# A graph layer with quantile sums: class sums moved from GpSimd to TensorE, and waits and orders changed around the gathers

**Trace summary.** How to read it: one execution, slowest core, us unless ns; L and a number is a source line. 1 busy time by engine, 2 the same in 40 slices (tenths; PEclk the granted TensorE clock), 3 DMA queues, 4 the chain that set the end, 5 groups by cost and what they waited for, 6 DMA issues and landing times.

```text
span 113.6 us, 4103 instructions; the slowest of 8 cores (110.5 to 113.6 us)
## 1 busy us (share of the span) xinstructions
PE 84.4 (74%) x1714; PEld 70.0 (62%) x1714; DVE 80.3 (71%) x307; ACT 57.7 (51%) x147; POOL 21.5 (19%) x76
## 2 busy tenths in 40 slices
PE   0000999949989839999999608999999998987500
PEld 0000323535769739999999508978999965985400
DVE  1592199899639999999999999999419998000410
ACT  5044688218569902467999996022859435002000
POOL 7991891600000000000537500000000000000000
PEclk9999999999999999999999995589999997699965
DMA  2969995000003670000000000000000000000030
GB/s 70 204 157 317 336 362 218 3 0 0 6 7 51 185 147 1 9 6 6 0 6 6 0 0 6 0 0 6 6 0 0 6 3 0 6 0 0 0 96 14
DMA packets 2930, 6.35 MB, mean 56 GB/s; under 512 B 796, under 2 KB 1372, under 8 KB 2908
## 3 DMA queue, kind: packets, MB, share of 16 engines
q1 hardware_dynamic: 2908, 6.05, 18.7%
HBM read 5.51 MB, written 0.54 MB: 53 GB/s over the span
## 4 chain that ended last, share of the span: by engine, by line
PE 41%; DVE 37%; DMA 9%; issue 3%; ACT 3%; SPq 2%; ACTq 0%
PE ps L1517 11%; DMA adj_in_sb<-in_adj 9%; DVE gather_hot L835 8%; PE ps L1548 6%; PE ps L1612 6%; DVE adj_in_sb L835 5%; DVE arena L990 4%; DVE arena L997 4%; PE ps L1419 3%; PE ps L1577 3%; PE ps L1558 2%; PE ps L1442 2%; PE ps L1456 1%; DVE onehot L816 1%; PE ps L1543 1%
## 5 line engine op out<-in xcount | busy, mean ns | idle before, releaser
L1517 PE MATMUL ps<-h_parts,adj_in_sb 128*128 128x64 bf16 x576 | 20.8, 202 | 0.3 <-DVE adj_in_sb L835 0.3
L1517 PEld LDWEIGHTS ps<-h_parts,adj_in_sb 128*128 128x128 f16 x576 | 20.2, 104 | 0.9 <-issue 0.9
L990 DVE TENSOR_TENSOR arena<-arena 128x256 f32<-128x256 f32 (+5 forms) x45 | 14.3, 341 | 4.8 <-ACT arena L1310 4.0
L1517 PE MATMUL ps<-h_parts,gather_hot 128*128 128x64 bf16 x456 | 14.0, 193 | 0.2 <-DVE gather_hot L835 0.2
L997 DVE TENSOR_TENSOR arena<-arena 128x256 f32<-128x256 f32 (+5 forms) x42 | 13.9, 348 | 0.0
L1517 PEld LDWEIGHTS ps<-h_parts,gather_hot 128*128 128x128 f16 x456 | 13.6, 98 | 0.5 <-issue 0.5
L1212 ACT ACTIVATE signs<-adj_in_sb,below 128x1024 f16<-128x1024 f32 x8 | 9.2, 1151 | 8.4 <-DMA adj_in_sb<-in_adj 8.2
L1417 PE MATMUL ps<-key_rows,ones_h 2*128 2x512 f16 x4 | 2.1, 536 | 11.7 <-ACT signs L1212 11.7
L1306 ACT ACTIVATE arena<-ps,kept 128x64 f32<-128x64 f32 x29 | 6.6, 348 | 7.7 <-DVE kept L933 5.3
L682 POOL TENSOR_TENSOR weighed<-arena,wgt 128x64 f32<-128x64 f32 (+1 forms) x8 | 3.1, 420 | 35.3 <-DVE wgt L969 32.9
L1318 ACT ACTIVATE diag<-ident,wgt 128x128 f32<-128x128 f32 x32 | 9.7, 411 | 0.0
(11 more groups left out here) (205 smaller groups left out, 163.3 us busy)
## 6 DMA issues: line engine op xcount, KB each, us to landing
adj_in_sb<-in_adj SPq DMA_DIRECT2D x8, 512.0 KB, 11.1
class_rows<-turned_rows SPq DMA_DIRECT2D x1, 416.0 KB, 5.0
x_sb<-in_x SPq DMA_DIRECT2D x1, 256.0 KB, 3.3
table<-h_sb SPq DMA_DIRECT2D x1, 256.0 KB, 7.3
place_row<-turned_rows SPq DMA_DIRECT2D x1, 256.0 KB, 5.0
out<-yb SPq DMA_DIRECT2D x2, 128.0 KB, 2.8
class_rows<-turned_rows SPq DMA_DIRECT2D x1, 224.0 KB, 5.2
class_rows<-turned_rows SPq DMA_DIRECT2D x1, 64.0 KB, 6.7
```

What stands on the lines that cost most here:

```text
L990: firsts.append(larger and note(nc.vector.tensor_tensor(exchange_at(k, m, c, larger), exchange_at(k, m, c, first), exchange_at(k, m, c, se ...
L1517: last = nc.tensor.matmul(gathered_ps[bank_of[g]][:, j, :], hot[:, t, j * P:(j + 1) * P], h_parts[:, t, part, :], start=(t, j, part) == (0 ...
```

**Starting point.**

| what | before |
|---|---|
| time, median of 3 runs | 114.71 us (114.14 to 115.51) |
| profiled execution, its own time | 115.43 us |
| its span on the slowest core (core 1) | 113.6 us; the 8 cores 110.5 to 113.6 |
| busy, TensorE matmul / VectorE / ScalarE / GpSimd | 84.4 / 80.3 / 57.7 / 21.5 us |
| gather matmuls (L1517), one-hots in adj_in_sb | 576 in 20.8 us |
| gather matmuls (L1517), one-hots in gather_hot | 456 in 14.0 us |
| products with diagonals (L1548), fp32 | 64 in 7.8 us |
| granted clock of TensorE, mean of core 1 | 0.934 |

**Task.**

```python
# per graph: N = 1024 nodes, C = 64 channels, adjacency symmetric, about 4 neighbours a node
h = relu(layernorm(x))
adj_ = adj with a full diagonal
# rows with more than 10 neighbours lose every skip-th one, and so do the columns (symmetric)
adj_d = dilate(adj_, mask)
# for each node and channel: sort the neighbours' h, interpolate the quantiles
#   0.25, 0.5, 0.75 of the m valid values, and add them with weights 0.25, 0.5, 0.25
agg = weighted_nanquantile(h, adj_d > 0)
out = h + agg
y = relu(out @ W1 + b1) @ W2 + b2        # 64 -> 128 -> 64
result = x + y * mask
```

**Change tried.**

`SUMMED_BY_POOL` becomes empty: the GpSimd loop over classes 3 and 4 goes, ScalarE makes their 12 diagonal matrices, and TensorE sums them as it does the others. The columns of a group are ordered by tile and then by slot, so that the operands of a one-hot have fewer dimensions. The turned lists (`turned`) still follow the first bank of keys, but group 0 no longer counts them among the copies it waits for. `tell` comes after the second tile of `move_own(1)`. VectorE sorts class 2 after the one-hots of groups 6 and 7 and after the flags. At the end TensorE sums class 0 ahead of the unplacing of batches 1 and 2, whose products are laid between the steps of batch 3. Scratch buffers are shared: `off_row` lies in `off_key`, with one more wait for it.

```diff
-    SUMMED_BY_POOL = [3, 4]
+    SUMMED_BY_POOL = []
...
-        pe_cols += [(k, t, s) for s in range(s0, s1) for t in range(nt)]
+        pe_cols += [(k, t, s) for t in range(nt) for s in range(s0, s1)]
...
                 ROW_BANKS.append(("keys", a, min(ROWS, first + n - a)))
-                if len(ROW_BANKS) == 1:
-                    ROW_BANKS.append(("turned", 0, 1))
         rows_through.append(len(ROW_BANKS))
+        if g == 0:
+            ROW_BANKS.append(("turned", 0, 1))
...
             gather_hot_through(5)
-            sort_together([(2, 0)])
             read_flags()
             gather_hot_through(7)
+            sort_together([(2, 0)])
             sort_together([(1, 0)], {2: [decide]})
...
                     act.wait_ge(places_in, 16)
+                    act.wait_ge(scalar_hot_ready, 2 + sum(SCALAR_HOTS.values()))
...
             act.wait_ge(weights_ready, 1)
+            weight_matrices(3)
+            weight_matrices(4)
             weight_matrices(2)
...
-            move_own(1, [tell] + [lambda: None] * 4)
+            move_own(1, [lambda: None, tell] + [lambda: None] * 3)
...
             subtract_part(2, 0)
-            unplace_batch(1)
             subtract_part(2, 1)
+            sum_class(0)
+            unplace_batch(1, 1)
+            hidden_layer(3)
+            unplace_batch(1, 2)
+            last_layer(3)
+            unplace_batch(1, 3)
             unplace_batch(2)
-            sum_class(0)
-            hidden_layer(3)
-            last_layer(3)
             unplace_batch(3)
```

More of the change, by code:

```diff
@@ L193, in quantile_gnn @@
         off_place = sb("off_place", [P, N], FP16)
-        off_key = sb("off_key", [P, 3 * HOT_COLS * P], FP16)
+        off_key = sb("off_key", [P, 3 * (HOT_COLS - 1) * P], FP16)
+        off_row = [off_key[:, i * N:(i + 1) * N] for i in range(2)]
         gather_hot = sb("gather_hot", [P, 2 * T * HOT_COLS * P], FP16)
         place_row = sb("place_row", [P, N], FP16)
-        off_row = [off_place, sb("off_row", [P, N], FP16)]
         minus_ident = sb("minus_ident", [P, P], BF16)
@@ L208, in quantile_gnn @@
                                   if k not in SUMMED_BY_POOL), P], FP32)
-        weighed = sb("weighed", [P, 4, 2, C], FP32)
         wgt = sb("wgt", [P, T, RANKS], FP32)
@@ L339, in keys_of, with like_keys @@
             if k in ROW_TILES:
-                rows_k = class_rows[k]
                 if nt == 1:
[L342 to L348, removed]
+                    return class_rows[k][:, s0:s1, :].rearrange("p s m -> p (s m)")
+                return class_rows[k][:, :, :].rearrange("p (t s) m -> p t (s m)", t=nt)[:, :, s0 * P:s1 * P]
+            return key_row[:, row_at[g]:row_at[g] + nt * (s1 - s0), :].rearrange("p n m -> p (n m)")
+        def like_keys(g, flat):
+            k, _, _ = GROUPS[g]
             nt = CLASSES[k][1]
-            return hot_buffers[g % HOT_BUFFERS][:, t, 0:nt * (s1 - s0) * P].rearrange("p (s t m) -> p s t m", t=nt, m=P)
+            return flat.rearrange("p (t x) -> p t x", t=nt) if k in ROW_TILES and nt > 1 else flat
         hot_buffers = [a[:, i * hot_size:(i + 1) * hot_size].rearrange("p (t n) -> p t n", t=T)
@@ L437, in quantile_gnn @@
         sorted_ready = {k: sem(f"sorted_ready{k}") for k in range(NK)}
-        aggregate_step = sem("aggregate_step")
-        aggregate_ready = {k: sem(f"aggregate_ready{k}") for k in SUMMED_BY_POOL}
         summed = sem("summed")
@@ L668, in _ @@
             pool.tensor_tensor(b2_parts[:, :], b2_rest[:, 1, :], b2_part[:, 2, :], ALU.add).then_inc(b2_ready, 1)
[L670 to L696, removed]
         @block.vector
@@ L834, in next_gather_hot @@
                         dve.wait_ge(gathered_sum, g - HOT_BUFFERS + 1)
-                note(nc.vector.tensor_scalar(hot_of(g, t), keys_of(g), node_key[:, t:t + 1], None, ALU.is_equal),
+                note(nc.vector.tensor_scalar(like_keys(g, hot_buffers[g % HOT_BUFFERS][:, t, 0:n * P]), keys_of(g), node_key[:, t:t + 1], None, ALU.is_equal),
                      gather_hot_ready)
@@ L1285, in scalar_gather_hot @@
                 for i, t in enumerate(ts):
-                    act.activation(off_key[:, i * n * P:(i + 1) * n * P].rearrange(
-                        "p (s t m) -> p s t m", t=CLASSES[GROUPS[g][0]][1], m=P), keys, ACT.Abs, bias=node_key[:, t:t + 1],
+                    act.activation(like_keys(g, off_key[:, i * n * P:(i + 1) * n * P]), keys, ACT.Abs, bias=node_key[:, t:t + 1],
                                    scale=-1.0).then_inc(off_ready, 1)
@@ L1537, in sum_class @@
                     into = sums[:, r0 + t - batch_tiles[b][0], :]
[L1538 to L1542, removed]
                     nc.tensor.matmul(into, h_own[:, r0 + t, :], ident[:, :], start=True, stop=False,
@@ L1588, in subtract_part, with unplace_batch @@
                 last.then_inc(y_left[q + 1], 1)
-            def unplace_batch(n):
-                r0, nt = batch_tiles[n]
+            def unplace_batch(n, tile=None):
+                r0, nt = batch_tiles[n] if tile is None else (tile, 1)
                 if n == 0:
```

**Outcome.** The edit saved 3.2% of the run time.

| | before | changed kernel |
|---|---|---|
| time, median of 4 runs | 115.11 us (114.14 to 115.96) | 111.57 us (110.77 to 112.62) |
| ratio | | 0.9683, 95% interval 0.9581 to 0.9785 |
| profiled execution, its own time | 115.43 us | 111.3 us |
| spans of the 8 cores, median | 111.9 us | 106.7 us |
| slowest core | 113.6 us | 109.6 us |

The kernel became 3.2% faster. The forecast was 6.0 us of gain from 114.7; 3.5 us were measured. The median core gained 5.2 us, but the time is that of the slowest core, and the cores now lie 5.0 us apart where they lay 3.1 us apart.

The account below looks back on a forecast made before the run. The prediction took TensorE as the always busy engine from about 44 us on. It summed 114.7 - 2.3 (start) - 2.5 (hole after group 5) - 1.8 (end) = 108.1, plus 0.6 for clock: 108.7 us, range 106.3 to 111.5.

Parts of the forecast that it names:

- this hole and both its parts: TensorE after group 5: 0.61 us for GpSimd's sum, 3.44 us for flags, about 2.6 us more in clock over 105 matmuls.
- the new order: VectorE makes the flags and group 6's one-hots ahead of sorting class 2, against the hole after group 5; 2.5 us net.
- twelve products at 0.9 us: Twelve fp32 products added to TensorE, about 0.9 us more, set against the 6.6 us of the hole after group 5.
- two of 1 to 1.5 us: Inside group 6, TensorE waits twice for ScalarE, which gets twelve more matrices at 0.31 us, 3.7 us in all.
- 6.6, less 0.9, less 2 to 3: Hole after group 5 with its clock loss, 6.6 us, less TensorE's added products, less two waits for ScalarE in group 6.
- the 2.5 that was taken: Net gain in us counted for the hole after group 5, after TensorE's added products and the waits for ScalarE.
- the whole 2.3 us: At 41.6 us TensorE waits 2.32 us for VectorE's top list; the earlier start of VectorE's one-hots was to save 2.3 us.
- 1.8 us from laying the unplacings into the chain of the last batch: At the end TensorE is busy 4.77 of 7.00 us; class 0 summed first and three unplacings fill some 1.8 us.
- 0.6 us for clock lost in new waits: Added to the summed time of 108.1 us for TensorE clock lost in the new waits, giving 108.7 us.

**Why the prediction was right in its direction and too high in its size.**

**The main cause of the gain.** Before the change TensorE stood still for 3.44 us ahead of group 6 on the slowest core (3.1 us in the mean of the eight), waiting for flags that VectorE made only after sorting class 2, and then ran the first 105 matmuls of the group in 5.76 us, 55 ns each, partly at 1.2 GHz. In the changed kernel it does not wait there, and the 105 take 3.24 us, 31 ns each, on all cores. The prediction named this hole and both its parts, and that was right. It is the largest single piece: 3.4 us of idle time and 1.7 us of clock in the mean of the cores. But 3.6 us were paid out again in the same stretch, so that it gave 1.5 us net, beside 2.4 from the early start and 2.2 from the denser end. The mean of the eight cores, from one profiled execution of each kernel, in us:

| kernel | to the first matmul of group 2 | groups 2 to 7 | to TensorE's last matmul | behind it | span |
|---|---|---|---|---|---|
| before | 49.6 | 33.5 | 23.1 | 5.8 | 111.9 |
| changed | 47.2 | 32.0 | 20.9 | 6.8 | 106.9 |
| changed, sums on GpSimd | 47.8 | 28.3 | 23.3 | 5.9 | 105.3 |
| changed, class 2 sorted first | 48.1 | 32.1 | 20.3 | 6.2 | 106.8 |
| changed, both of these | 47.2 | 33.0 | 21.3 | 5.9 | 107.4 |
| changed, start as before | 48.9 | 31.9 | 20.8 | 6.1 | 107.8 |
| changed, end as before | 47.5 | 32.4 | 22.9 | 5.7 | 108.5 |

**What closes the hole.** The prediction gave the credit to the new order. The runs show a more mixed picture. With the two classes summed by GpSimd again, the order decides: with the old one a 3.1 us hole comes back on all eight cores, groups 2 to 7 take 33.0 us in place of 28.3, and the kernel is 3.0 us slower by the ratios (medians 112.57 and 109.08 us). With the sums on TensorE, the old order costs nothing that can be measured: 110.07 us against 111.57, with groups 2 to 7 in 32.1 and 32.0 us. TensorE is then still busy with its own sums until 1.0 us after the flags are there. Filling the hole with that work is worth little, 33.0 us with the hole and 32.1 with it filled: 3.4 us of idle time and 1.5 us of lost clock go, and 2.7 us of products and a wait of 0.97 us for ScalarE come. VectorE is also less hindered: eight one-hots of 256 columns take 1.65 us without GpSimd's sums and 2.77 us beside them. The Trainium skill, page Advanced Engine Details and Errata, section VectorE Performance Modes, says that VectorE's second SBUF port is shared with GpSimd, and that GpSimd's instructions and those of VectorE in a two-port mode interfere with or block each other; these two durations agree with it.

**The sums on TensorE cost, they do not gain.** This is the name of the change, and with everything else kept it costs 2.5 us: 111.57 us against 109.08 with GpSimd's sums back. The prediction counted twelve products at 0.9 us for TensorE. Each fp32 product is two records of about 0.11 us when they run one after the other, so the twelve are 24 records, and the two stretches around group 5 grew by 1.0 and 1.7 us (0.36 to 1.39, and 0.65 to 2.32). The step that failed was this term of the sum: 0.9 us was forecast and 2.7 measured, a factor of three. The error was hidden in part in two places. ScalarE was overrated: twelve more matrices made one wait of 0.97 us in group 6, where the prediction counted two of 1 to 1.5 us. And the terms as they were written (6.6, less 0.9, less 2 to 3) leave 2.7 to 3.7 us, not the 2.5 that was taken. From the start of group 2 to the end of group 7 the slowest cores of the two traces took 35.0 and 31.8 us, a gain of 3.3 us where the prediction had 2.5. But the slowest core had lost the most clock behind the hole: there the 105 matmuls took 5.76 us, and 4.5 to 4.8 us on six others. In the mean of the cores the stretch gained 1.5 us.

**The start was booked in full, and a part of it was lost again.** The prediction took off the whole 2.3 us that TensorE waited for the top list. The wait did shrink to 0.15 us. With the start as before and all else changed the kernel was 2.0 us slower by the ratios, give or take 1.4, and 1.2 us by the mean span. Two things that the prediction did not have work against each other here. The first is clock. Behind the old wait the clock fell on six of the eight cores; on core 3 of the kernel before it was

```profile
41.97 0.42 PE L1657 MATMUL ps<-spread,ones_f 16*128 16x48 f32 x2 [2.32 <-DVE spread L886]
42.32 4.52 PE L1477 MATMUL ps<-h_parts,onehot 128*128 128x64 bf16 x96
```

where the 96 matmuls take 2.97 us at full clock, on core 1 for one. In the changed kernel this is gone. The second is a wait that no semaphore releases. After the same 21 matmuls of group 1, TensorE stands still for 2.16, 1.62, 1.24, 0.50, 1.24, 0, 1.66 and 0 us on cores 0 to 7. With the start as before, this wait is gone on all eight. What ends it can be inferred from the DMA queues. Here is the stretch from 41 to 42 us on core 0, which waits until 44.13:

```profile
q1 hardware_dynamic: 263, 0.16, 50.6%
q8 instruction: 1, 0.02, 6.0%
```

One packet of the instruction queue starts in it; the page of the changed kernel counts 16 of them with 0.26 MB, so 16 KB each. In the trace it runs from 41.76 to 42.73 us, and TensorE goes on 1.40 us after it has landed. On the other five cores that wait the packet lands between 40.92 and 43.56 us, and TensorE goes on 1.3 to 1.7 us after it each time, however long it has waited. On cores 5 and 7, which have no wait, the packet lands at 40.54 and 40.70 us, 1.3 to 1.5 us before TensorE reaches that point (42.0 us). That TensorE waits for this block is inferred from these times; no semaphore shows it. The Trainium skill, page Runtime: NRT & Kernel Launch, section Instruction fetch mechanics, says that the sequencer streams an engine's instructions in blocks of 16 KiB with a DMA queue of its own, and that this is mostly hidden. The packet's size agrees; here it was not hidden on six of eight cores. Why the block is late was not settled: with the 256 KB place row loaded only afterwards, the mean wait at this point was 0.5 us, against 1.05 in the changed kernel and 1.2 to 1.6 in four others that start as early.

**The end came out near its forecast.** The prediction had 1.8 us from laying the unplacings into the chain of the last batch. With the end as before the kernel was 1.8 us slower by the ratios (113.25 us), and from the end of group 7 to its last matmul TensorE took 2.0 us longer in the mean (22.9 us against 20.9). On three of the eight cores, though, the sum of class 0 met the low clock: 5.22 us on core 0 and 4.45 on cores 5 and 6, against 2.78 elsewhere. From 90 to 98 us the granted clock is 0.57 on core 0 and 1.00 on core 1. With the old end the sum took 2.78 us on all eight. What makes the clock fall there was not found: the short waits for the layers ahead of the sum (0.19, 0.23 and 0.32 us) are the same on core 1, which keeps full clock, and on core 6, which does not. In this trace the cores also took 6.8 us from TensorE's last matmul to the end, 1 us more than before. Five kernels with the same end took 5.9 to 6.2 us, so most of this belongs to that execution and not to the change.

**From the cores to the time.** The slowest core of the changed kernel had both the longest wait for instructions (2.16 us) and the longest sum at the low clock (2.4 us more than 2.78). The fastest core, core 3, had 0.50 us and none, and ended at 104.6 us against 109.6:

```profile
core 0: 109.6 us, clock 0.945
...
core 3: 104.6 us, clock 0.990
```

The prediction added 0.6 us for clock lost in new waits, evenly. In the sum of class 0 the eight cores lost 0.7 us in the mean, but the slowest lost 2.4. The median core gained 5.2 us, near the 6.0 forecast; the slowest gained 4.0. That is another reason why 108.7 us was too low. The median of 111.57 us lies 0.07 above the range, which ended at 111.5; the ratio times 114.7 gives 111.1, just inside. That the mean core comes near the forecast is in part luck: there the start and the end gave slightly more than was booked (2.4 and 2.2 us for 2.3 and 1.8), the middle gave 1.0 us less, and the errors inside each of them cancelled in part. Together they make 6.1 us, of which the longer stretch behind TensorE took 1.0.

**The whole in steps.** By the ratios, the start, the end and the flat one-hots together bring 3.1 us (to 112.57 us); the new order, with the sums on GpSimd, brings another 3.0 (to 109.08); moving the sums to TensorE takes 2.5 us of that back (to 111.57). The size of a step depends on the order in which they are taken: with the sums on TensorE, the new order brings nothing.

**What to carry to other kernels.**

An engine's idle hole can be closed by making its data earlier or by giving it work. The second looks the same in the trace, but it gains little if the work had a free engine before (here 33.0 to 32.1 us, against 33.0 to 28.3 with the data made earlier). So try each part of a change of many parts alone. Count the records of a product in the trace, not the products in the source, before pricing fp32 work. When waits of the busiest engine are taken away, look at all cores for what it runs into next, since the metric follows the core that has the most of it.

**What the runs showed of the hardware that was not expected.**

- TensorE, once it ran 2.3 us ahead of its old schedule, waited up to 2.16 us (2.46 us with GpSimd's sums back) at a fixed point of its program. It went on 1.2 to 1.7 us after a 16 KB packet of the instruction queue had landed, on every core that waited, in the changed kernel and in those with GpSimd's sums back and with class 2 sorted first. In the kernel before, a wait for data just ahead of that point had hidden it on every core.
- The same 24 fp32 records took 2.78 us at full clock and 4.2 to 5.4 us where the granted clock fell inside them. With GpSimd's sums back and a wait of 0.7 to 1.0 us ahead of them, they did so on all eight cores; with both edits, and no such wait, on five; in the changed kernel on three; with the old end on none.
- The eight one-hots of 768 columns in group 2 took 2.71 us when the tile was the outer dimension of the columns and 4.24 us before, when it was the inner and the operands had one dimension more; those of 512 columns took 2.19 us either way. GpSimd's sums are not the reason: with them back, the 768 columns took 2.72 us.
